# First input, first values and second modulation of a fused attention and expert layer re-ordered around the first heads

## The chip, the cores and the metric

The kernel runs on one core of one Trainium2 chip. The metric is the device time of one execution in microseconds (us). Later text names the engines as the profile does: PE is the matrix engine (PEld its weight loads), DVE the vector engine, ACT the scalar engine, POOL the GpSimd engine, and SP the engine that issues every DMA of this kernel. For this kernel a difference of about 0.2% (3.2 us) is what a measurement can tell from no change.

## What is computed

The reference is one transformer layer with a modulation (cut to what matters here; biases and the second half are shortened):

```python
x = L0_attn_x                                   # 8 x 512 x 256
mod = (silu(c) @ wmod).reshape(8, 6, 1, 256)
sa, ca, ga, sb, cb, gb = (mod[:, j] for j in range(6))
ga = (2 * (ga >= 0) - 1) * maximum(abs(ga), 0.25)      # gb the same
h = layernorm(x) * (1 + ca) + sa
q, k, v = h @ W_Q, h @ W_K, h @ W_V             # 16 heads of 128
x = x + ga * (softmax(mask(q k^T / sqrt(128))) v @ W_O)
h = layernorm(x) * (1 + cb) + sb
x = x + gb * expert_feed_forward(h)
```

The change touches the attention half only, and of that the preparation of the first batch and the first 14 of its 16 heads.

## The kernel before, in words

**Precision.** Every large product is made in three passes of rounded parts (`split_product`, L602 to L607): a tensor is kept as a rounded part (`_hi`) and the rest (`_lo`), and hi·hi, lo·hi and hi·lo are added up in PSUM. So each tensor that goes into a product needs one instruction that rounds it (on ACT) and one that subtracts (DVE or POOL).

**Order of work.** 8 batches of 16 heads make 128 steps; `walk` (L213) writes them out for every engine, each engine with its own `step` function, and the engines meet at semaphores alone. The instructions of an engine run in the order written. In step i of head h:

- PE (L717): the scores of head i, in four query tiles (t = 3, 2, 0, 1); then queries and keys of head i+1 (`queries_keys`, 12 matmuls of 512 columns); then the output projection of head i-3 (`project`), the weighted values of head i-2, and in odd steps the values of the next pair of heads (`values`, 24 matmuls of 256 columns).
- DVE (L553 on): adds the mask and takes the row maxima (four instructions, called the masks here), reciprocal (L566), the `_lo` parts of queries and keys (`qk_lo`), the 32x32 block transposes of the probabilities (L529, five instructions, called the turns), `z_lo`, and in odd steps the `_lo` part of the values (L585).
- ACT (L407 on): four exponentials, `qk_evacuate` for head i+1 (rounds queries and keys out of PSUM), `round_turned` for head i-1 (L382, waits for a DMA), `z_evacuate`, in odd steps the rounding of the values (L428), and in the first batch, at the end of chosen steps, one piece of weights or one pair of gates.
- POOL (L330 on): multiplies the probabilities by the reciprocal sums, stages the weights of head i+2 (L309, L311), splits the turned probabilities of head i-1 (L317), and in the first batch one piece of weights at the end of chosen steps.
- SP (L243 on): waits for all five turns of head i, stores the turned blocks to DRAM (L247), waits until they have landed, loads them back in four transfers (L253), and after that the other loads of the step.

**PSUM.** Scores use banks 0, 1 and 2; the values use banks 1 and 2 as well (`V_BANK`), so that the score tiles t = 2 and t = 1 of the following step wait until the values are evacuated (`v_split`). Bank 5 (`Z_BANK`) takes the weighted values, banks 6 and 7 the projections (`ACC_BANK`), and before the first head they take the transposed input.

**Weights of values and output.** Both are split in four pieces of 512 KB (`wv`, `wo`). They pass through one staging tile, `stage`: at the start the four pieces of `wv` are loaded; ACT rounds a piece (`weights_hi`, L400), POOL or DVE subtracts (`weights_lo`, L210); then SP loads the `wo` piece of the same number over it. When that happens is set by three tuples (L96 to L98). ACT and POOL treat piece k of `wv` in step `WV_AT[k]`; SP issues the load of `wo` piece k in step `WV_AT[k] + 1`, behind the stores and loads of that step; ACT and POOL treat that piece in step `WO_AT[k]`. SP's branch (L269 to L271) reads

```python
if h == WV_AT[k] + 1:
    sp.wait_ge(wv_split[k], 1)
    sp.dma_start(stage[:, k * CHUNK:(k + 1) * CHUNK], wo_d[:, k * CHUNK:(k + 1) * CHUNK])\
      .then_inc(wo_loaded[k], DMA_INC)
```

and ACT's, the last thing of its step, is `if h == WO_AT[k]: weights_hi(k, wo_loaded, wo_flat[0], wo_hi)`, whose first instruction waits for `wo_loaded[k]`. POOL's `weights_lo` of the same step, also the last there, waits for `wo_hi[k]`.

`GATES_AT` says in which steps PE spreads two of the eight gate rows over all partitions (`gates_to_all`, L664, into banks 1 and 2) and ACT copies them (L441); the score tiles t = 2 and t = 1 of the next step wait for the copies.

**Before the first head.** DVE measures and centres the input (L457, L469), POOL stages the first two heads' weights; PE makes the first modulation (shift and scale of the attention, L633), transposes the input (L614), then the second modulation (shift and scale of the feed-forward half) and the gates' product (L648); ACT evacuates the transposed input with shift and scale to `ht32` (L365) and rounds it (L371); DVE and POOL subtract (L477, L323); then the queries and keys of head 0 follow, with DVE bounding the gates (L508 to L516) at the same time. The values of the first pair come in step 1.

Of the kernel before, what the change touches and what calls it, by code (L numbers as in the profile page):

```python
# [72 lines left out]
def attention_layer(nc, shared, x, wqk_d, wv_d, wo_d, c_d, wmod_d, up_d, small, x1, p_dram):  # L73
# [22 lines left out]
    WV_AT = (0, 1, 3, 4)  # L96
    WO_AT = (2, 5, 6, 7)
    GATES_AT = (0, 2, 4, 6)  # L98

    with ExitStack() as ctx:  # L100
# [67 lines left out]
        ln_ready = sem("ln_ready")  # L168
        ln_psum = sem("ln_psum")
# [59 lines left out]
        def _(sp):  # L229
# [58 lines left out]
        def _(pool):  # L288
# [65 lines left out]
        def _(act):  # L354
# [35 lines left out]
            act.wait_ge(consts, 5)  # L390
            act.wait_ge(mod_ready, 1)
            ht_evacuate(0, (ACC_BANK, ACC_BANK + 1), 0, slice(0, 1))
            ht_round(0, 0)
            qk_evacuate(0)
            act.wait_ge(g8, 5)
            act.activation(gates8_parts[0], gates8, ACT.Copy).then_inc(g8_hi, 1)

            def weights_hi(k, loaded, dst, done):
                act.wait_ge(loaded[k], DMA_INC)
                act.activation(dst[:, k * CHUNK:(k + 1) * CHUNK], stage[:, k * CHUNK:(k + 1) * CHUNK],  # L400
                               ACT.Copy).then_inc(done[k], 1)

            def step(i, h, b, n, before, first=False, last=False):
# [21 lines left out]
                if h % 2:  # L425
                    for half in range(2):
                        act.wait_ge(v_psum, i + half)
                        act.activation(v[0][:, 2 * half:2 * half + 2, :].rearrange("p t n -> p (t n)"),  # L428
                                       psum[:, V_BANK[half], :], ACT.Copy).then_inc(v_hi, 1)
                if first:  # L430
                    for k in range(CHUNKS):
                        if h == WV_AT[k]:
# [5 lines left out]
                        if h == GATES_AT[k]:  # L438
                            for m in range(2):
                                act.wait_ge(gate_psum, 2 * k + m + 1)  # L440
                                act.activation(gates[:, 2 * k + m, :], psum[:, V_BANK[m], :], ACT.Copy)\  # L441
                                   .then_inc(gate_copied, 1)
# [9 lines left out]
        def _(dve):  # L452
# [39 lines left out]
            layer_norm_apply(0)  # L492

            def shift_and_scale(k, bank):
# [9 lines left out]
            dve.wait_ge(mod_psum, 2)  # L504
            shift_and_scale(1, 1).then_inc(mod_ready, 1)

            dve.wait_ge(mod_psum, 3)
            dve.tensor_copy(gates8, psum[0:B, 2, :]).then_inc(g8, 1)  # L508
            dve.wait_ge(g8, 1)
            dve.tensor_scalar(gates8s, gates8, 0.0, 2.0, ALU.is_ge, ALU.mult).then_inc(g8, 1)  # L510
            dve.scalar_tensor_tensor(out=gates8a, in0=gates8, scalar=-1.0, in1=gates8,
                                     op0=ALU.mult, op1=ALU.max).then_inc(g8, 1)
            dve.wait_ge(g8, 3)
            dve.tensor_scalar(gates8a, gates8a, GATE_MIN, None, ALU.max).then_inc(g8, 1)
            dve.wait_ge(g8, 4)
            dve.scalar_tensor_tensor(out=gates8, in0=gates8s, scalar=-1.0, in1=gates8a,  # L516
                                     op0=ALU.add, op1=ALU.mult).then_inc(g8, 1)
            qk_lo(0, 0)
            qk_lo(0, 1)
            dve.wait_ge(g8_hi, 1)  # L520
            dve.tensor_tensor(gates8_parts[1], gates8, gates8_parts[0], ALU.subtract).then_inc(g8_ready, 1)
# [25 lines left out]
            def step(i, h, b, n, before, first=False, last=False):  # L547
# [32 lines left out]
                if h % 2:  # L580
                    for half in range(2):
                        dve.wait_ge(v_hi, i + half)
                        out = v[1][:, 2 * half:2 * half + 2, :].rearrange("p t n -> p (t n)")
                        hi = v[0][:, 2 * half:2 * half + 2, :].rearrange("p t n -> p (t n)")
                        dve.tensor_tensor(out, psum[:, V_BANK[half], :], hi, ALU.subtract).then_inc(v_split, 1)  # L585
                if first and h == 0:
                    weights_lo(dve, 0, wv_hi, wv_flat, wv_split)
# [13 lines left out]
        def _(pe):  # L601
# [25 lines left out]
            def modulation(first_cols, bank):  # L627

                at = 0
# [6 lines left out]
                last.then_inc(mod_psum, 1)  # L636

            pe.wait_ge(c_act, 1)
            pe.wait_ge(wmod_loaded, DMA_INC)
            modulation((0, D), 0)  # L640
            pe.wait_ge(consts, 5)
            layer_norm_transposes(0, (ACC_BANK, ACC_BANK + 1))

            pe.wait_ge(wmod_rest_loaded, DMA_INC)
            modulation((3 * D, 4 * D), 1)
            for k in range(2):
                for c in range(DC):
                    last = pe.matmul(psum[0:B, 2, k * D:(k + 1) * D], act_c[:, c, :],  # L648
                                     wmod[:, c, (3 * k + 2) * D:(3 * k + 3) * D],
                                     start=(c == 0), stop=(c == DC - 1))  # L650
            last.then_inc(mod_psum, 1)

            pe.wait_ge(ht_split, DC)
            queries_keys(0, 0)
            pe.wait_ge(mod_ready, 2)
            pe.wait_ge(g8, 1)
# [10 lines left out]

            def scores(i, h, b, before, first):
# [36 lines left out]
            def values(i, pair, n):  # L705
                pe.wait_ge(s_masked, i * NT + NT)
                for t in range(NT):
                    for c in range(DC):
                        last = split_product(psum[:, V_BANK[t // 2], (t % 2) * 2 * P:(t % 2 + 1) * 2 * P],
                                             lambda s: hts[n][s][:, c, t * P:(t + 1) * P],  # L710
                                             lambda m: wv[m][:, pair, c, :], c == 0, c == DC - 1)
                    if t % 2:
                        last.then_inc(v_psum, 1)

            def step(i, h, b, n, before, first=False, last=False):
# [10 lines left out]
                if not first or h >= 3:  # L726
                    if first and h >= 3 and (h - 3) % (H // CHUNKS) == 0:
                        pe.wait_ge(wo_split[(h - 3) // (H // CHUNKS)], 1)
                    if h == 3:
                        pe.wait_ge(acc_gated, b + 1)  # L730
                    project(i - 3, (h - 3) % H)
                if not first or h >= 2:
                    if h % 2 == 0:
                        pe.wait_ge(v_split, i)
                    weighted_values(i - 2, h % 2)
                if h % 2:
                    if first and h // 2 % (PAIRS // CHUNKS) == 0:
                        pe.wait_ge(wv_split[h // 2 // (PAIRS // CHUNKS)], 1)
                    values(i, h // 2, n)
# [730 lines left out]
```

## Time and profile before

| | |
|---|---|
| time, median of 3 runs | 1580.48 us (1579.83 to 1580.79) |
| time of the profiled execution | 1576.89 us |
| its span, first to last instruction | 1574.8 us |
| mean granted clock of PE | 0.991 of full |
| busy share of the span | PE 97%, PEld 87%, DVE 66%, POOL 65%, ACT 57% |
| DMA moved | 220.58 MB, mean 140 GB/s |

The span and the time differ by 2.1 us, which lie outside the first and last instruction. A busy PE is not one at its peak, since matmuls overlap and their ends are modelled: how far PE got is read from the starts of its instructions. The granted clock is given as a share of full speed; 1.00 is 2.4 GHz and 0.50 is 1.2 GHz.

### The profile page before, as it was taken

Reading aid. Unit: us, or ns where it says so; the run is one execution under the profiler, and the core shown is the slowest. Engines: PE = TensorE matmul, PEld = TensorE weight load, DVE = VectorE, ACT = ScalarE, POOL = GpSimd, SP = SyncE. Lnnn points to the kernel's source line nnn. Section 1 sums busy time; section 2 is a strip of 40 time slices with the busy share of each in tenths; the row PEclk is TensorE's granted clock in tenths of the full one; section 3 lists DMA queues with packets and bytes.
Section 4 is the critical chain, followed back from the end, with each engine's and each line's share of the span. In section 5 each row is a group of like instructions: output and inputs, shape, how many; then the busy total and the mean of one; then the engine's idle time right before and its main releaser. Section 6 shows DMA issues by size and latency. Waiting matters only on the chain. (4 is left out here: it accounts for less than half of the span.)

```text
span 1574.8 us, 27504 instructions
## 1 busy us (share of the span) xinstructions
PE 1524.2 (97%) x9432; PEld 1371.1 (87%) x9432; DVE 1032.7 (66%) x2866; ACT 904.4 (57%) x1907; POOL 1028.8 (65%) x1007
## 2 busy tenths in 40 slices
PE   7899999999999999999999999999999868999998
PEld 5788988999999999999999999999999757888887
DVE  5676676767676766676667667766766555666543
ACT  4766656566656665556655665566666443444442
POOL 3996777777766777787768777866777623433432
PEclk9999999999999999999999999999999979999999
DMA  6554555444544444454455444544454431232221
GB/s 250 173 164 138 179 160 161 135 142 154 163 144 140 156 154 135 151 172 137 139 157 164 134 143 152 171 137 143 148 163 134 134 118 57 81 108 81 82 101 47
DMA packets 172573, 220.58 MB, mean 140 GB/s; under 512 B 12346, under 2 KB 168034, under 8 KB 172178
## 3 DMA queue, kind: packets, MB, share of 16 engines
q1 hardware_dynamic: 172434, 218.84, 44.0%
q8 instruction: 74, 1.21, 0.3%
q14 instruction: 65, 0.53, 0.1%
HBM read 126.42 MB, written 92.37 MB: 139 GB/s over the span
## 5 line engine op out<-in xcount | busy, mean ns | idle before, releaser
L330 POOL TENSOR_SCALAR probs<-probs,inv_sum 128x512 f32<-128x512 f32 (+3 forms) x512 | 262.9, 533 | 275.3 <-DVE inv_sum L566 275.3
L317 POOL TENSOR_TENSOR pt_lo<-pt_lo,pt_hi 128x1280 fp32r<-128x1280 f32 x128 | 378.5, 2957 | 26.7 <-ACT pt_hi L382 25.4
L407 ACT ACTIVATE probs<-probs,neg_max 128x512 f32<-128x512 f32 (+3 forms) x512 | 281.9, 552 | 178.6 <-DVE neg_max L553 178.6
L382 ACT ACTIVATE pt_hi<-pt_lo 128x1280 fp32r<-128x1280 f32 x128 | 163.1, 1274 | 146.8 <-DMA pt_lo<-p_dram 146.7
L529 DVE STREAM_TRANSPOSE blocks<-probs 128x384 f32<-128x384 f32 (+2 forms) x640 | 236.5, 415 | 6.7 <-POOL probs L330 5.9
L553 DVE CUSTOM_DVE_ANT_0 probs<-psum,mask 128x512 f32<-128x512 f32 (+3 forms) x512 | 220.6, 485 | 4.9 <-PE psum L605 4.2
L605 PE MATMUL psum<-ht_lo,ws_hi 128*128 128x512 f32 x512 | 202.3, 395 | 0.0
L605 PE MATMUL psum<-ht_hi,ws_lo 128*128 128x512 f32 x512 | 202.2, 395 | 0.0
L605 PE MATMUL psum<-ht_hi,ws_hi 128*128 128x512 f32 x512 | 202.1, 395 | 0.0
L535 DVE TENSOR_TENSOR z_lo<-psum,z_hi 128x512 fp32r<-128x512 f32 x128 | 88.4, 691 | 164.6 <-ACT z_hi L388 164.3
L605 PE MATMUL psum<-kt_hi,qt_hi 128*128 128x512 f32 (+3 forms) x512 | 169.8, 332 | 8.7 <-DVE v_lo L585 4.6
L311 POOL TENSOR_TENSOR ws_lo<-wqk,ws_hi 128x512 fp32r<-128x512 f32 x128 | 165.0, 1289 | 19.5 <-POOL ws_hi L309 4.5
L605 PE MATMUL psum<-pt_hi,v_hi 128*128 128x512 f32 (+3 forms) x512 | 166.0, 324 | 2.5 <-POOL pt_lo L317 2.5
L605 PE MATMUL psum<-pt_lo,v_hi 128*128 128x512 f32 (+3 forms) x512 | 166.4, 325 | 0.0
L605 PE MATMUL psum<-pt_hi,v_lo 128*128 128x512 f32 (+3 forms) x512 | 166.3, 325 | 0.0
L605 PE MATMUL psum<-kt_lo,qt_hi 128*128 128x512 f32 (+3 forms) x512 | 164.8, 322 | 0.0
L605 PE MATMUL psum<-kt_hi,qt_lo 128*128 128x512 f32 (+3 forms) x512 | 164.6, 322 | 0.0
L940 POOL TENSOR_TENSOR f_gated<-f_gated,f_wb 128x512 f32<-128x512 f32 x48 | 62.1, 1294 | 136.2 <-ACT f_gated L1015 136.2
L605 PE MATMUL psum<-wo_hi,z_hi 128*128 128x256 f32 x512 | 144.6, 282 | 4.9 <-DVE z_lo L535 4.9
L605 PE MATMUL psum<-wo_lo,z_hi 128*128 128x256 f32 x512 | 143.8, 281 | 0.0
L605 PE MATMUL psum<-wo_hi,z_lo 128*128 128x256 f32 x512 | 143.5, 280 | 0.0
L605 PE MATMUL psum<-wv_hi,ht_hi 128*128 128x256 f32 x512 | 141.8, 277 | 0.0
(169 smaller groups left out, 3937.9 us busy)
## 6 DMA issues: line engine op xcount, KB each, us to landing
p_dram<-blocks SPq DMA_DIRECT2D x128, 640.0 KB, 3.1
pt_lo<-p_dram SPq DMA_DIRECT2D x512, 160.0 KB, 3.0
f_wb<-w_dram SPq DMA_DIRECT2D x16, 768.0 KB, 5.1
xin<-in_x SPq DMA_DIRECT2D x8, 512.0 KB, 4.6
xres<-in_x SPq DMA_DIRECT2D x8, 512.0 KB, 5.4
x_dram<-y SPq DMA_DIRECT2D x8, 512.0 KB, 4.3
xin<-x_dram SPq DMA_DIRECT2D x8, 512.0 KB, 4.3
xres<-x_dram SPq DMA_DIRECT2D x8, 512.0 KB, 4.7
```

The source lines that it names most:

```text
L311: pool.tensor_tensor(ws[1][:], src, ws[0][:], ALU.subtract).then_inc(w_staged, 1)
L317: pool.tensor_tensor(flat[1], flat[1].bitcast(F32), flat[0], ALU.subtract).then_inc(pt_split, 1)
L330: pool.tensor_scalar(row, row, inv_sum[:, t:t + 1], 1.0, ALU.mult, ALU.mult).then_inc(p_norm, 1)
L382: act.activation(pt_hi[h % 2][:].rearrange("p r s q -> p (r s q)"), pt_lo[h % 2][:].bitcast(F32).rearrange("p r s q -> p (r s q)"), ACT.Copy)\
L407: act.activation(row, row, ACT.Exp, bias=neg_max[:, t:t + 1], scale=-1.0, accum_out=row_sum[:, t:t + 1]).then_inc(p_exp, 1)
L529: dve.transpose(blocks[:, :, first:first + 3 * (count - 1) + 1:3, :].rearrange("p c j q -> p j c q"), probs[:, at:at + count * P].rearrang ...
L535: dve.tensor_tensor(z[1][:], psum[:, Z_BANK, :], z[0][:], ALU.subtract).then_inc(z_split, 1)
L553: dve.tensor_tensor_reduce(out=probs[:, tile_at(t):tile_at(t + 1)], in0=psum[:, S_BANK[t], S_COL[t]:S_COL[t] + width], in1=mask[:, SEQ - w ...
L605: last = pe.matmul(out, stationary(s), moving(m), start=start and n == 0, stop=stop and n == len(PASSES) - 1, skip_group_check=skip)
L940: pool.tensor_tensor(gated[:, n % LAG, :], gated[:, n % LAG, :], wb[b % 2][:, n, :], ALU.mult)\
```

## The change

The first input is rounded by ACT straight out of PSUM, while DVE writes `ht32` from the same banks; the transposes go tile by tile behind the centring; POOL stages head 0's weights after the centring. Of the second modulation one half stays ahead of head 0 (into bank 5), the other goes behind step 0's queries and keys; the gates' product goes to step 1 (into bank 6), the DVE work on the gates to steps 1 to 3. The first values are made ahead of the scores of head 0, from a first `wv` piece that is loaded ahead of the rest of the modulation weights and split by ACT and POOL before step 0. The tuples for weight pieces and gates change. `v_evacuate`, `v_lo`, `gates_bounded`, `gates_rest` and `gates_product` are the old instructions as functions. Cut to its core, first the tuples, the loads (SP) and POOL:

```diff
-    WV_AT = (0, 1, 3, 4)
-    WO_AT = (2, 5, 6, 7)
-    GATES_AT = (0, 2, 4, 6)
+    WV_AT = (-1, 2, 5, 11)
+    WO_AT = (0, 4, 7, 13)
+    GATES_AT = (4, 6, 10, 12)
...
             sp.dma_start(wqk[:, 0:2, :], wqk_d[:, 0:2, :]).then_inc(wqk_loaded, DMA_INC)
-            sp.dma_start(wmod[:, :, 2 * D:], wmod_v[:, :, 2 * D:]).then_inc(wmod_rest_loaded, DMA_INC)
             for k in range(CHUNKS):
+                if k == 1:
+                    sp.dma_start(wmod[:, :, 2 * D:], wmod_v[:, :, 2 * D:]).then_inc(wmod_rest_loaded, DMA_INC)
                 sp.dma_start(stage[:, k * CHUNK:(k + 1) * CHUNK], wv_d[:, k * CHUNK:(k + 1) * CHUNK])\
                   .then_inc(wv_loaded[k], DMA_INC)
...
             pool.wait_ge(wqk_loaded, DMA_INC)
+            pool.wait_ge(ln_ready, 1)
             stage_weights(0, 0)
             pool.wait_ge(ht_hi, 1)
+            pool.wait_ge(ht32_ready, DC)
             pool.tensor_tensor(hts[0][1][:, 1, :], ht32[:, 1, :], hts[0][0][:, 1, :], ALU.subtract).then_inc(ht_split, 1)
+            weights_lo(pool, 0, wv_hi, wv_flat, wv_split)
             stage_weights(1, 1)
```

ACT ahead of step 0, and its addition inside the step:

```diff
             act.wait_ge(consts, 5)
+            weights_hi(0, wv_loaded, wv_flat[0], wv_hi)
             act.wait_ge(mod_ready, 1)
-            ht_evacuate(0, (ACC_BANK, ACC_BANK + 1), 0, slice(0, 1))
-            ht_round(0, 0)
+            act.wait_ge(ln_psum, DC)
+            for c in range(DC):
+                if c:
+                    act.wait_ge(ht32_ready, 1)
+                act.activation(hts[0][0][:, c, :], psum[:, ACC_BANK + c, :], ACT.Identity,
+                               bias=mod_t[:, c, 0:1], scale=mod_t[:, DC + c, 0:1])                   .then_inc((h_first, ht_hi)[c], 1)
             qk_evacuate(0)
-            act.wait_ge(g8, 5)
-            act.activation(gates8_parts[0], gates8, ACT.Copy).then_inc(g8_hi, 1)
+            v_evacuate(1)
...
+                if first and h == 3:
+                    act.wait_ge(g8, 5)
+                    act.activation(gates8_parts[0], gates8, ACT.Copy).then_inc(g8_hi, 1)
```

DVE ahead of step 0 (the second `shift_and_scale` and the bounding of the gates leave this place), and its additions inside the step:

```diff
             layer_norm_statistics(0)
-            layer_norm_apply(0)
...
+            dve.wait_ge(ln_rstd, 1)
+            for t in range(NT):
+                dve.tensor_scalar(xin[:, t, :], xin[:, t, :], mv[:, t, 0:1], rstd[:, t:t + 1],
+                                  ALU.subtract, ALU.mult).then_inc(ln_tile, 1)
+            dve.wait_ge(ln_tile, NT)
+            dve.sem_inc(ln_ready, 1)
             dve.wait_ge(mod_psum, 1)
             shift_and_scale(0, 0).then_inc(mod_ready, 1)
+            dve.wait_ge(mod_ready, 1)
+            dve.wait_ge(ln_psum, DC)
+            for c in (1, 0):
+                if c == 0:
+                    dve.wait_ge(h_first, 1)
+                dve.tensor_scalar(ht32[:, c, :], psum[:, ACC_BANK + c, :], mod_t[:, DC + c, 0:1], mod_t[:, c, 0:1],
+                                  ALU.mult, ALU.add).then_inc(ht32_ready, 1)
+            dve.wait_ge(ht32_ready, DC)
             ht_rest(0, 0, 0)
...
+            v_lo(1)
...
+                if first and h == 1:
+                    dve.wait_ge(mod_psum, 2)
+                    shift_and_scale(1, Z_BANK).then_inc(mod_ready, 1)
+                if first and h == 2:
+                    gates_bounded(1)
                 dve.wait_ge(p_exp, i * NT + NT)
                 dve.reciprocal(inv_sum[:], row_sum[:]).then_inc(sum_inv, 1)
...
-                if first and h == 0:
-                    weights_lo(dve, 0, wv_hi, wv_flat, wv_split)
+                if h % 2 and not (first and h == 1):
+                    v_lo(i)
+                if first and h == 1:
+                    gates_bounded(0)
+                if first and h == 2:
+                    gates_bounded(2)
+                if first and h == 3:
+                    gates_rest()
```

PE ahead of step 0, in the scores, and at the end of the step:

```diff
             pe.wait_ge(wmod_rest_loaded, DMA_INC)
-            modulation((3 * D, 4 * D), 1)
...
+            modulation((3 * D,), Z_BANK)
             pe.wait_ge(ht_split, DC)
             queries_keys(0, 0)
-            pe.wait_ge(mod_ready, 2)
-            pe.wait_ge(g8, 1)
+            pe.wait_ge(mod_ready, 1)
+            pe.wait_ge(wv_split[0], 1)
+            values(1, 0, 0)
...
                     if t in (2, 1):
-                        if h % 2 == 0 and not (first and h == 0):
+                        if first and h == 0:
+                            pe.wait_ge(v_split, 1 if t == 2 else 2)
+                        elif h % 2 == 0:
                             pe.wait_ge(v_split, before if t == 2 else i)
...
+                if first and h == 0:
+                    modulation((4 * D,), Z_BANK, DC * B).then_inc(mod_psum, 1)
+                if first and h == 1:
+                    gates_product()
-                if h % 2:
+                if h % 2 and not (first and h == 1):
...
                     values(i, h // 2, n)
```

In ACT's step the gates' copies also move ahead of the weight pieces. PE's transposes run tile by tile (each behind its own `ln_tile`), both halves of a tile together.

## Rows read from the trace of the kernel before

**Rows 1.** Waits of PE, 25.3 to 66 us: waiting, releaser, total, times, longest.
```profile
PE psum L605 <- DVE v_lo L585: 2.5, 1, 2.5
PE psum L605 <- ACT gates L441: 0.9, 1, 0.9
```

**Rows 2.** Stretches: length, busy (xcount) of PE PEld DVE ACT POOL, PEclk, DMA, GB/s.
```profile
45.56:48.55 2.99, 2.99 (x8) 2.30 (x7) 0.95 (x7) 2.49 (x9) 2.99 (x3) 0.50 0.92 229
36.82:39.60 2.78, 2.78 (x25) 2.73 (x24) 1.35 (x3) 2.06 (x8) 1.30 (x3) 1.00 0.79 204
64.00:100.00 36.00, 35.88 (x213) 31.26 (x212) 27.85 (x75) 26.69 (x58) 32.45 (x27) 1.00 0.55 170
```

**Rows 3.** Timeline of PE to head 0: start, duration, line, tiles [idle before <-releaser].
```profile
6.61 3.56 PE L633 MATMUL psum<-act_c,gates 128*128 128x8 f32 x16 [6.61 <-DMA gates<-in_wmod]
11.48 1.94 PE L614 MATMUL psum<-ident,xin 128*128 128x128 f32 x8 [1.31 <-DVE xin L469]
16.56 3.58 PE L648 MATMUL psum<-gates,act_c 128*8 128x256 f32 x8
...
21.09 0.63 PE L605 MATMUL psum<-ht_hi,ws_lo 128*128 128x512 f32 x1
21.52 0.45 PE L605 MATMUL psum<-ht_hi,ws_hi 128*128 128x512 f32 x1
...
22.03 0.40 PE L605 MATMUL psum<-ht_hi,ws_lo 128*128 128x512 f32 x1
```

**Rows 4.** Timeline of DVE and POOL ahead of head 0.
```profile
8.46 2.87 DVE L469 TENSOR_SCALAR xin<-xin,mv,rstd 128x256 f32<-128x256 f32 x4 [1.21 <-POOL rstd L302]
...
15.40 1.26 POOL L323 TENSOR_TENSOR ht_lo<-ht,ht_hi 128x512 fp32r<-128x512 f32 x1 [4.86 <-ACT ht_hi L371]
15.42 1.78 DVE L477 TENSOR_TENSOR ht_lo<-ht,ht_hi 128x512 fp32r<-128x512 f32 x1 [3.93 <-ACT ht_hi L371]
```

**Rows 5.** ACT's evacuations of 128x512 from PSUM at L365: ns min/median/max.
```profile
L365 ACT ACTIVATE ht<-psum,mod_t x18: 767/776/782, 12.7 to 1180.7; 128x512 f32<-128x512 f32 x18
```

**Rows 6.** Page, part 5: DVE subtracting from PSUM: busy, mean ns | idle before.
```profile
L535 DVE TENSOR_TENSOR z_lo<-psum,z_hi 128x512 fp32r<-128x512 f32 x128 | 88.4, 691 | 164.6 <-ACT z_hi L388 164.3
```

**Rows 7.** Timeline of DVE and ACT, steps 0 and 1: masks, turns, exponentials.
```profile
26.45 0.67 DVE L553 CUSTOM_DVE_ANT_0 probs<-psum,mask 128x512 f32<-128x512 f32 x1
...
31.85 1.08 DVE L529 STREAM_TRANSPOSE blocks<-probs 128x384 f32<-128x384 f32 x3
...
35.62 0.72 ACT L407 ACTIVATE probs<-probs,neg_max 128x512 f32<-128x512 f32 x1 [2.85 <-DVE neg_max L553]
```

**Rows 8.** Timeline of SP: loads of step 0, a wo load of step 2.
```profile
36.27 1.75 SPq L253 DMA_DIRECT2D pt_lo<-p_dram  x4
...
57.07 0.43 SPq L271 DMA_DIRECT2D stage<-in_wo  x1
```

**Rows 9.** DMA issues, KB, us to landing: stage at 57.07, xin at 1.25.
```profile
stage<-in_wo SPq DMA_DIRECT2D x1, 512.0 KB, 5.2
...
xin<-in_x SPq DMA_DIRECT2D x1, 512.0 KB, 3.9
```

**Rows 10.** Timeline of ACT, step 2: the first piece of wo.
```profile
53.07 1.06 ACT L400 ACTIVATE wo_hi<-stage 128x1024 fp32r<-128x1024 f32 x1 [0.70 <-DMA stage<-in_wo]
```

**Rows 11.** Timeline of PE, steps 0 to 2.
```profile
30.15 1.18 PE L664 MATMUL psum<-wo_lo,wo_hi 8*128 8x512 f32 x4
31.98 0.50 PE L605 MATMUL psum<-kt_hi,qt_hi 128*128 128x512 f32 x1 [0.66 <-DVE kt_lo L484]
...
34.01 0.45 PE L605 MATMUL psum<-ht_hi,ws_hi 128*128 128x512 f32 x1
...
36.82 0.32 PE L605 MATMUL psum<-wv_hi,ht_hi 128*128 128x256 f32 x1
...
40.50 0.50 PE L605 MATMUL psum<-kt_hi,qt_hi 128*128 128x512 f32 x1 [0.76 <-DVE kt_lo L484]
...
45.30 0.46 PE L605 MATMUL psum<-ht_hi,ws_hi 128*128 128x512 f32 x1
```

More of the change, by code:

```diff
@@ L424, in step @@
                     z_evacuate(i - 2)
-                if h % 2:
[L426 to L429, printed above, removed]
+                if h % 2 and not (first and h == 1):
+                    v_evacuate(i)
+                if first and h == 3:
+                    act.wait_ge(g8, 5)
+                    act.activation(gates8_parts[0], gates8, ACT.Copy).then_inc(g8_hi, 1)
                 if first:
                     for k in range(CHUNKS):
+                        if h == GATES_AT[k]:
+                            for m in range(2):
+                                act.wait_ge(gate_psum, 2 * k + m + 1)
+                                act.activation(gates[:, 2 * k + m, :], psum[:, V_BANK[m], :], ACT.Copy)\
+                                   .then_inc(gate_copied, 1)
                         if h == WV_AT[k]:
@@ L437, in step @@
                             weights_hi(k, wo_loaded, wo_flat[0], wo_hi)
[L438 to L442, printed above, removed]
             def tail():
@@ L518, in _, with v_lo @@
+            dve.wait_ge(ht32_ready, DC)
+            ht_rest(0, 0, 0)
             qk_lo(0, 0)
             qk_lo(0, 1)
-            dve.wait_ge(g8_hi, 1)
-            dve.tensor_tensor(gates8_parts[1], gates8, gates8_parts[0], ALU.subtract).then_inc(g8_ready, 1)
+            def v_lo(i):
+                for half in range(2):
+                    dve.wait_ge(v_hi, i + half)
+                    out = v[1][:, 2 * half:2 * half + 2, :].rearrange("p t n -> p (t n)")
+                    hi = v[0][:, 2 * half:2 * half + 2, :].rearrange("p t n -> p (t n)")
+                    dve.tensor_tensor(out, psum[:, V_BANK[half], :], hi, ALU.subtract).then_inc(v_split, 1)
@@ new lines, in _, with gates_bounded @@
+            v_lo(1)
+            def gates_bounded(part):
+                if part == 0:
+                    dve.wait_ge(mod_psum, 3)
+                    dve.tensor_copy(gates8, psum[0:B, ACC_BANK, :]).then_inc(g8, 1)
+                    dve.wait_ge(g8, 1)
+                    dve.tensor_scalar(gates8s, gates8, 0.0, 2.0, ALU.is_ge, ALU.mult).then_inc(g8, 1)
+                elif part == 1:
+                    dve.scalar_tensor_tensor(out=gates8a, in0=gates8, scalar=-1.0, in1=gates8,
+                                             op0=ALU.mult, op1=ALU.max).then_inc(g8, 1)
+                    dve.wait_ge(g8, 3)
+                    dve.tensor_scalar(gates8a, gates8a, GATE_MIN, None, ALU.max).then_inc(g8, 1)
+                else:
+                    dve.wait_ge(g8, 4)
+                    dve.scalar_tensor_tensor(out=gates8, in0=gates8s, scalar=-1.0, in1=gates8a,
+                                             op0=ALU.add, op1=ALU.mult).then_inc(g8, 1)
@@ L635, in modulation, with values @@
                         at += B
[L636 to L644, printed above, removed]
-            modulation((3 * D, 4 * D), 1)
[L646 to L654, printed above, removed]
-            pe.wait_ge(mod_ready, 2)
-            pe.wait_ge(g8, 1)
+                return last
+            def values(i, pair, n):
+                for t in range(NT):
+                    for c in range(DC):
+                        last = split_product(psum[:, V_BANK[t // 2], (t % 2) * 2 * P:(t % 2 + 1) * 2 * P],
+                                             lambda s: hts[n][s][:, c, t * P:(t + 1) * P],
+                                             lambda m: wv[m][:, pair, c, :], c == 0, c == DC - 1)
+                    if t % 2:
+                        last.then_inc(v_psum, 1)
             def gates_to_all(k):
@@ L666, in gates_to_all, with gates_product @@
                     last.then_inc(gate_psum, 1)
+            pe.wait_ge(c_act, 1)
+            pe.wait_ge(wmod_loaded, DMA_INC)
+            modulation((0, D), 0).then_inc(mod_psum, 1)
+            pe.wait_ge(consts, 5)
+            for t in range(NT):
+                pe.wait_ge(ln_tile, t + 1)
+                for c in range(DC):
+                    last = pe.transpose(psum[:, ACC_BANK + c, t * P:(t + 1) * P],
+                                        xin[:, t, c * P:(c + 1) * P], ident[:])
+                    if t == NT - 1:
+                        last.then_inc(ln_psum, 1)
+            pe.wait_ge(wmod_rest_loaded, DMA_INC)
+            modulation((3 * D,), Z_BANK)
+            pe.wait_ge(ht_split, DC)
+            queries_keys(0, 0)
+            pe.wait_ge(mod_ready, 1)
+            pe.wait_ge(wv_split[0], 1)
+            values(1, 0, 0)
+            def gates_product():
+                for k in range(2):
+                    for c in range(DC):
+                        last = pe.matmul(psum[0:B, ACC_BANK, k * D:(k + 1) * D], act_c[:, c, :],
+                                         wmod[:, c, (3 * k + 2) * D:(3 * k + 3) * D],
+                                         start=(c == 0), stop=(c == DC - 1))
+                last.then_inc(mod_psum, 1)
             def scores(i, h, b, before, first):
```

54 lines of the change are left out of this document (20 added, 34 removed).

## The prediction, made before the changed kernel was run

> **What bounds the kernel now.** I read PE's waits first, then the busy time by stretches, then the timelines of the first 66 us, engine by engine, because the diff changes nothing behind head 13. After 66 us PE is full: in 64 to 100 us it is busy 35.88 of 36.00 us [rows 2], and the table above gives 97% over the span. So whatever PE loses or gains in the first heads reaches the end unchanged, and work moved on other engines counts only if PE waits for it. Before 66 us the reader should see two things: PE's waits there, 2.5 us for the `_lo` part of the values and 0.9 us for the gates' copies [rows 1], and a stretch after the first of them (45.56 to 48.55 us) in which the granted clock is 0.50, that is 1.2 in place of 2.4 GHz [rows 2]. Those 2.99 us at half rate cost 1.5 us. Ahead of head 0 PE does the modulations and the gates' product in the path of the first queries and keys, and the first of those matmuls run at the low level as well: 0.63 us long and 0.43 apart at 21.09 and 21.52, 0.40 long at 22.03 [rows 3].
>
> **The front.** The first modulation ends at 6.61 + 3.56 = 10.17. The transposes (1.94) waited for the centring until 11.48 [rows 3]; the centring's four instructions took 2.87 beside POOL's staging [rows 4]. With the staging behind it the centring takes at most that. I take the centring as done by 10.17 (staging no longer beside it), so the transposes end at 12.1; the other bound is 1.3 later. Then ACT rounds the two halves from PSUM, 0.78 each [rows 5], to 13.7; DVE's two `ht32` instructions (0.69 each, the nearest row being [rows 6]) run beside them. The subtractions follow as before, the longer taking 1.78 [rows 4]: queries and keys of head 0 begin at 15.6, not behind the gates' product, which ends at 16.56 + 3.58 = 20.1 [rows 3]. The half modulation left there (half of 3.56) fits between 12.1 and 15.6. The remaining modulation weights are loaded one 512 KB piece later; at the 229 GB/s of [rows 2] that is 2.3 us, at worst 0.6 past the 1.7 us of slack. I take 0. Staging head 0's weights (POOL, at most two instructions of 1.3 us like the subtraction in [rows 4]) ends near 12.5 and is covered.
>
> The twelve matmuls of queries and keys take 2.8 us at full clock (36.82 - 34.01, [rows 11]). In the trace of before the rate came back at 21.6, 5.0 us after dense work began at 16.56 [rows 3]; with dense work from 15.6 that puts all twelve at 0.43, 5.1 us, to 20.7. (Bounds: 2.8 to 5.1.) Then the values, 2.78 [rows 2], to 23.5. POOL's split of the first `wv` piece begins at 15.6 and is twice as wide as the 1.26 us subtraction [rows 4], so 2.5: ready at 18.1, covered. The second half of the values is evacuated in 0.78 [rows 5] and subtracted in 0.69 [rows 6], with hand-offs to 25.1. Only then DVE starts the masks of head 0, which began at 26.45 [rows 7]. **So of the 4.5 us gained at the queries, 1.35 are left at the masks**; the rest is spent on the values, which leave step 1.
>
> **Step 0 to 2, where the change decides.** `WO_AT[0]` becomes 0 and `WV_AT[0]` becomes -1. SP therefore issues the load of `wo` piece 0 in step 0, and ACT waits for it at the end of its own step 0, ahead of the exponentials of head 1. (For pieces 1 to 3 SP is still one step ahead: steps 3, 6, 12 against 4, 7, 13.) But in step 0 SP must first wait for all five turns, store them, wait for the landing, and issue four loads. Before, the turns ended at 31.85 + 1.08 = 32.93 [rows 7] and the four loads went out from 36.27 for 1.75 us [rows 8]. All of it 1.35 earlier: loads from 34.9, the `wo` load at 36.7. In step 2 such a load, issued at 57.07 behind the same four loads, landed 5.2 us later [rows 8, 9]. Here it lands at 41.9. The quickest landing of such a size is `xin`'s 3.9 [rows 9], in an empty queue; that bound is 40.6. The Trainium skill's "DMA: Bandwidth & Descriptors", section "Anatomy of one DMA", fits another issue path with 2.0 us plus bytes over 436 GB/s; an estimate by that page is 3.2 us, landing at 39.9 and a sum lower by 2.0 than mine. The row decides.
>
> ACT rounds the piece in 1.06 [rows 10], to 43.0, and is free for the exponentials of head 1 only then, whereas the masks stand ready from about 31.6. Queued behind that wait on ACT: the exponentials, the rounding of queries and keys of head 2, the rounding of turned head 0; behind it on POOL (which waits for ACT's half of the piece) the products with the reciprocal sums. PE has the scores of head 1, queries and keys of head 2 and the gates' product to do (2.0 + 2.8 + at most 3.6) and stands still from about 37 us. Before, the scores of head 2 began 40.50 - 35.62 = 4.9 us after the first exponential of head 1 [rows 7, 11]: now at 47.9. There they waited 2.5 us [rows 1], which goes, since these values were evacuated before head 0; they take 34.01 - 31.98 = 2.0 [rows 11]. Queries and keys of head 3 begin at 49.9 in place of 45.30 [rows 11]: **+4.6 us**.
>
> **What else counts.** The clock: after some 10 us of standing still I expect the low level at the restart. Before it cost 1.5 us [rows 2]; a return 5.0 us after dense work [rows 3] would cost 2.5. Change 0 to +1.0, I take +0.5. The 0.9 us wait for gate copies [rows 1] goes from step 2: -0.9; gates now go to steps 4, 6, 10, 12, with ACT copying before it waits for weights; 0 to +0.9 may come back there, I take 0. The first spreading of the gates (1.18, [rows 11]) was done before 45.30 and is not now: +1.2. The moved half modulation and the gates' product run in time in which PE stands still anyway, and if they did not, at full clock they would cost half of 1.78 and of 3.58, 2.7 in all. DVE's gate instructions sit where it waits for ACT: 0. The other weight pieces lie in steps with PE full and at most one piece per step as before: 0; POOL comes out of the block late, and if the weights of head 4 are staged after 49.9 that is up to +1.
>
> Sum: 4.6 + 0.5 - 0.9 + 1.2 = **+5.4 us**. The profiled execution took 1576.89 (span 1574.8), 3.6 below the median of the runs; the difference is added to the median: 1580.48 + 5.4 = **1585.9 us**.
>
> **Rivals.** *The load is early enough (faster).* The block costs nothing if `wo` piece 0 is in by 31; then the scores of head 2 begin when PE is ready: head 1's scores at 31.98 - 1.35 = 30.6, plus 2.0, 2.8 and half of 3.58, at 37.2, and head 3's queries at 39.2, 6.1 ahead. With the low clock gone (-1.5), -0.9 and +1.2 this is -7.3: 1573.2. Each us of landing after 31 costs one. The break-even would be a landing near 36.5, before the load can be issued (36.7) unless the turns end sooner. The order in the code speaks against it; for it speaks only that my timeline of the first step is worked out, not seen. Chance 0.09. *The block is there but cheaper (same).* The clock returns early at the front (-2.3) or the load lands after 3.9 (-1.3): +1.8 to +3.1, about 1583.0. Chance 0.17. *POOL becomes the bound as well.* Its products, staging and splits start after 43, and gate copies wait as in step 2: +1 and +0.9 and the upper clock, about 1588.3. Chance 0.12, for its rows in the first steps show it with little to spare. My forecast has 0.62.
>
> **How the numbers follow.** About 0.2% (3.2 us) is what a measurement of this kernel tells from no change. Slower by more: forecast and POOL case, 0.74. Within: the cheap block, 0.17. Faster: 0.09. The range runs from 1582.0 (the cheap block with most of its gains) to 1588.5 (the upper bounds together); it leaves out the fast rival and the tails.
>
> **What would show it.** In the changed profile: queries and keys of head 0 from 15.6 and the masks of head 0 from 25.1; ACT idle from about 29 until its `wo` rounding near 42, with that transfer named as releaser; PE idle some 10 us ahead of the scores of head 2, then a stretch with clock 0.50; no wait of PE for the values in step 2. I am wrong if ACT's `wo` rounding starts before 36, if the idle time lies elsewhere, or if PE loses time again after 66 us.

## The result, and the profile after

Over 20 runs each, the kernel before took 1579.11 us (median) and the changed kernel 1584.92 us: ratio 1.0042, 95% interval 1.0030 to 1.0053, that is 4.7 to 8.4 us slower. The forecast was 1585.9 us, slower. The profiled execution of the changed kernel took 1585.03 us, against 1576.89 of the profiled one before. PE's busy share is the same 97%, on the page of the changed kernel:

```profile
span 1583.2 us, 27510 instructions
...
PE 1528.8 (97%) x9432; PEld 1377.5 (87%) x9432; DVE 1032.6 (65%) x2867; ACT 903.7 (57%) x1906; POOL 1032.2 (65%) x1008
```

Where the time went is read best by one mark per head: when its queries and keys begin on PE. Their difference to before, in us:

| head | 0 | 1 | 2 | 3 | 4 | 5 | 7 | 11 | 15 | 31 |
|---|---|---|---|---|---|---|---|---|---|---|
| after - before | -4.39 | -1.48 | +0.11 | **+5.68** | +1.96 | +3.40 | +5.10 | +4.71 | +6.79 | +5.71 |

The front gains 4.4 us, all of it is gone by head 2, and head 3 is 5.7 us late. Of this 3.7 us come back by head 4, because the kernel before has its low clock, its second spreading of the gates and its wait for their copies there. Later waits and the spreadings still due lose it again, and from head 26 on the delay stays at 5.7; that heads 3 and 31 show nearly the same number is chance. PE's timeline of the changed kernel answers to [rows 3, 11] (columns as there):

```profile
6.61 3.55 PE L681 MATMUL psum<-act_c,gates 128*128 128x8 f32 x16 [6.61 <-DMA gates<-in_wmod]
10.01 1.95 PE L712 MATMUL psum<-ident,xin 128*128 128x128 f32 x8
12.12 1.88 PE L681 MATMUL psum<-act_c,gates 128*128 128x8 f32 x8 [0.17 <-DMA gates<-in_wmod]
15.68 0.80 PE L654 MATMUL psum<-ht_hi,ws_hi 128*128 128x512 f32 x1 [1.69 <-POOL ht_lo L328]
...
20.97 0.28 PE L654 MATMUL psum<-wv_hi,ht_hi 128*128 128x256 f32 x1
...
23.80 0.40 PE L654 MATMUL psum<-kt_hi,qt_hi 128*128 128x512 f32 x1
...
28.59 0.95 PE L681 MATMUL psum<-act_c,gates 128*128 128x8 f32 x8
30.77 0.50 PE L654 MATMUL psum<-kt_hi,qt_hi 128*128 128x512 f32 x1 [1.23 <-DVE kt_lo L500]
...
37.21 1.89 PE L730 MATMUL psum<-gates,act_c 128*8 128x256 f32 x8
47.30 0.79 PE L654 MATMUL psum<-kt_hi,qt_hi 128*128 128x512 f32 x1 [8.20 <-DVE kt_lo L500]
...
50.98 0.63 PE L654 MATMUL psum<-ht_hi,ws_hi 128*128 128x512 f32 x1
```

The transposes no longer wait for the centring, the queries of head 0 begin at 15.68 in place of about 20.1, the values run from 20.97 ahead of the scores at 23.80. Then, in front of the scores of head 2, PE stands still for 8.20 us. PE's waits to 70 us, and the one above 0.5 us in 70 to 220 us, answer to [rows 1] (waiting, releaser, total, times, longest):

```profile
PE psum L654 <- DVE kt_lo L500: 9.4, 2, 8.2
PE psum L681 <- DMA gates<-in_wmod: 6.8, 2, 6.6
PE psum L654 <- POOL ht_lo L328: 1.7, 1, 1.7
PE psum L654 <- DVE v_lo L541: 1.2, 1, 1.2
...
PE psum L654 <- DVE v_lo L541: 1.2, 1, 1.2
```

The wait is put down to DVE's `kt_lo`, but DVE itself was waiting for ACT. The timelines of ACT, SP, DVE and POOL in the changed kernel show where it starts; they answer to [rows 4, 7, 8, 10]:

```profile
28.79 0.60 ACT L383 ACTIVATE kt_hi<-psum 128x512 fp32r<-128x512 f32 x1
41.49 1.06 ACT L398 ACTIVATE wo_hi<-stage 128x1024 fp32r<-128x1024 f32 x1 [12.10 <-DMA stage<-in_wo]
...
34.84 2.08 SPq L256 DMA_DIRECT2D pt_lo<-p_dram  x4
36.96 0.43 SPq L274 DMA_DIRECT2D stage<-in_wo  x1
...
8.46 1.38 DVE L518 TENSOR_SCALAR xin<-xin,mv,rstd 128x256 f32<-128x256 f32 x4 [1.21 <-POOL rstd L305]
25.23 0.68 DVE L597 CUSTOM_DVE_ANT_0 probs<-psum,mask 128x512 f32<-128x512 f32 x1
58.70 2.55 DVE L559 SCALAR_TENSOR_TENSOR xres<-y 8x512 f32<-8x512 f32 x1
69.41 2.63 DVE L565 TENSOR_TENSOR wo_lo<-xres,wo_lo 8x512 fp32r<-8x512 f32 x1
...
57.72 2.98 POOL L320 TENSOR_TENSOR pt_lo<-pt_lo,pt_hi 128x1280 fp32r<-128x1280 f32 x1 [0.19 <-ACT pt_hi L388]
...
68.56 2.94 POOL L320 TENSOR_TENSOR pt_lo<-pt_lo,pt_hi 128x1280 fp32r<-128x1280 f32 x1
```

The masks of head 0 began only 1.22 us earlier than before. ACT then does nothing for 12.10 us, from 29.39 to 41.49, and the releaser is the load of `wo` piece 0, which SP issued at 36.96, behind the four loads of the turned blocks. It landed after 4.5 us, as the DMA issues of 36.9 to 37.3 us in the changed kernel say, against 5.2 in [rows 9]:

```profile
stage<-in_wo SPq DMA_DIRECT2D x1, 512.0 KB, 4.5
```

Busy time by stretches of the changed kernel (columns as in [rows 2]):

```profile
15.68:20.97 5.29, 5.29 (x13) 4.13 (x13) 0.69 (x1) 0.60 (x1) 2.32 (x1) 1.00 1.01 434
30.77:34.12 3.35, 3.35 (x12) 3.11 (x13) 2.04 (x6) 0.00 (x0) 1.76 (x2) 0.56 0.45 168
47.30:50.98 3.68, 3.68 (x12) 3.39 (x13) 3.08 (x8) 0.81 (x2) 3.53 (x3) 0.50 0.48 178
64.00:100.00 36.00, 33.54 (x204) 29.02 (x204) 31.03 (x75) 23.77 (x53) 29.83 (x30) 1.00 0.46 140
...
1280.00:1320.00 40.00, 30.66 (x134) 25.55 (x135) 20.91 (x50) 15.79 (x21) 12.38 (x7) 0.78 0.28 99
```

The scores of head 1 (30.77) and head 2 (47.30) ran near the low level of the clock, 1.2 GHz, and took 3.35 and 3.68 us against 2.03 in [rows 11]. In 64 to 100 us PE is busy 33.54 of 36.00 us, 35.88 before [rows 2]: it loses a little again after 66 us. The last row lies in the feed-forward half, which the diff doesn't touch. The two profiled executions differ there too (granted clock 0.78 here; the same 40 us of the kernel before ran at 0.87), which is why the spans are 8.4 us apart while head 31 is only 5.71 late. I therefore read each profile by the delay of head 31 and use the medians for the kernel's time.

### The profile page after: what moved, and what is told of

Read it like the earlier page. It is cut to its first block and busy times, and to the rows that moved or that the text cites. A ratio compares the mean times of both kernels' runs of the same rounds, so it can differ in the third digit from the quotient of the medians.

```text
span 1583.2 us, 27510 instructions
## 1 busy us (share of the span) xinstructions
PE 1528.8 (97%) x9432; PEld 1377.5 (87%) x9432; DVE 1032.6 (65%) x2867; ACT 903.7 (57%) x1906; POOL 1032.2 (65%) x1008
## 3 DMA queue, kind: packets, MB, share of 16 engines
q8 instruction: 74, 1.21, 0.3%
```

## The experiments

**Theory A:** the loss is ACT's wait for a load that is issued in the same step, at the end of a long round trip; without it the rest of the change would gain. **Theory B:** the loss lies in the other moves (the values ahead, the gates over later heads), and the wait is hidden or nearly so. Numbers of head 31 below are its start minus that of the kernel before, in us, from one trace each; ratios are to the kernel before, measured beside it. The numbers of head 31 also hold what no edit touches: PE's wait for `v_lo` in step 18 does not occur in the changed kernel and in experiment 1, took 0.51 us in the kernel before and 1.61 us in experiment 6. So differences of up to some 1.6 us between two of them decide nothing.

**1. The load issued ahead of step 0**, everything else as changed:

```diff
+            sp.wait_ge(wv_split[0], 1)
+            sp.dma_start(stage[:, 0:CHUNK], wo_d[:, 0:CHUNK]).then_inc(wo_loaded[0], DMA_INC)
...
-                        if h == WV_AT[k] + 1:
+                        if k and h == WV_AT[k] + 1:
```

> The changed kernel with one edit: SP issues the load of wo piece 0 ahead of step 0, as soon as the first wv piece is split, and not behind the stores and loads of step 0. The order of work on ACT stays as it is. Theory A (ACT's wait for that load in step 0 is the whole loss): ACT's idle time ahead of its first wo rounding falls from 12.1 us to under 1 us, the scores of head 2 begin when PE is ready, at about 39 us in place of 47.3, and the low clock behind them goes (another 2 us); the queries of head 31 move 10 us earlier, so the kernel is 4 to 5 us faster than before (about 1574.6, ratio 0.997). Theory B (the spread modulation, gates and pieces cost PE time elsewhere): ACT's idle time moves to another wait and the time stays within 2 us of the changed kernel, ratio 1.003 to 1.005.

Measured: 1576.16 us, ratio 0.9989 (0.9978 to 1.0000). ACT's timeline of this kernel has the rounding with no idle time ahead of it:

```profile
29.34 1.05 ACT L400 ACTIVATE wo_hi<-stage 128x1024 fp32r<-128x1024 f32 x1
```

Head 31 goes from +5.71 to -0.24, so the wait is worth 5.95 us by the trace (by the two ratios 0.0053, or 8.4 us, with some 2.5 us of uncertainty). Theory A has the cause right, but its gain of 4 to 5 us over the kernel before is not shown: the interval reaches 1.0000. Head 4 is 6.65 us early and head 31 only 0.24. Some 2.4 us of this difference are no loss, since the kernel before has spread the gates twice by head 4 and this one not yet. The rest is lost in new waits of PE (this kernel, first to 70 us, then 70 to 220 us) and at the low clock; the two `kt_lo` waits and the stretch at 30.82 lie ahead of head 4 and had made its lead smaller:

```profile
PE psum L656 <- DVE kt_lo L502: 2.4, 2, 1.2
PE psum L656 <- DVE v_lo L543: 1.6, 1, 1.6
...
PE psum L656 <- DVE v_lo L543: 1.2, 1, 1.2
PE psum L656 <- ACT gates L453: 0.8, 1, 0.8
```

```profile
30.82:33.94 3.12, 3.12 (x13) 2.93 (x13) 2.05 (x6) 0.81 (x2) 2.97 (x3) 0.61 0.40 151
92.59:96.20 3.61, 3.61 (x13) 3.32 (x14) 1.97 (x9) 2.54 (x8) 2.03 (x1) 0.55 0.57 182
```

One suspect stands in DVE's and POOL's timelines of this kernel, a gate instruction of 8 rows that takes 2.86 us and ends 0.54 us after POOL's subtraction:

```profile
49.77 2.86 DVE L561 SCALAR_TENSOR_TENSOR xres<-y 8x512 f32<-8x512 f32 x1
...
49.13 2.96 POOL L322 TENSOR_TENSOR pt_lo<-pt_lo,pt_hi 128x1280 fp32r<-128x1280 f32 x1
```

**2. `wo` piece 0 rounded one step later**, its load still issued in step 0:

```diff
-    WO_AT = (0, 4, 7, 13)
+    WO_AT = (1, 4, 7, 13)
```

> The changed kernel with WO_AT = (1, 4, 7, 13): only ACT's and POOL's place of wo piece 0 moves, from step 0 to step 1; the load stays where it is and lands near 41.5. Theory A: ACT meets that wait behind the rounding of the turned head 0, which itself ends near 41, so 0 to 1.5 us of wait is left and the kernel comes out 3 to 5 us faster than before (1574 to 1576). Theory B: no better than the changed kernel.

Measured: 1576.49 us, ratio 0.9993 (0.9982 to 1.0004), head 31 at -1.87. ACT's timeline:

```profile
40.71 1.06 ACT L398 ACTIVATE wo_hi<-stage 128x1024 fp32r<-128x1024 f32 x1 [0.42 <-DMA stage<-in_wo]
```

The load may stay where it is; one step between issue and wait takes ACT's idle time from 12.10 to 0.42 us. The ratios don't part this from the early load, so the distance from issue to wait is enough to mend the loss. Theory A's gain of 3 to 5 us is not there: PE waits 2.36 us for POOL's `pt_lo` in step 2 and 2.43 us for `kt_lo` in step 3.

**3. The wait alone, in the kernel before:**

```diff
-    WO_AT = (2, 5, 6, 7)
+    WO_AT = (0, 5, 6, 7)
+    LOAD_AT = (0, 2, 4, 5)
...
-                        if h == WV_AT[k] + 1:
+                        if h == LOAD_AT[k]:
```

In ACT's step the rounding of `wo` was also moved behind the copies of the gates.

> The kernel before with nothing of the change but the wait: wo piece 0 is loaded in step 0 and rounded at the end of ACT's step 0, behind the gates' copies. Theory A: the exponentials of head 1 begin some 9 us later (near 44.4 in place of 35.6), the 2.5 us wait for the values and the 0.9 us one for the gates shrink by 2 to 3 us in all; the kernel is 6 to 8 us slower than before (ratio 1.004 to 1.005). Theory B: the wait by itself is absorbed, 0 to +2 us.

Measured: 1581.75 us, ratio 1.0029 (1.0017 to 1.0042), head 31 at +4.91, head 3 at +6.61. ACT's and PE's timelines repeat the picture of the changed kernel:

```profile
42.11 1.06 ACT L401 ACTIVATE wo_hi<-stage 128x1024 fp32r<-128x1024 f32 x1 [9.51 <-DMA stage<-in_wo]
...
47.92 0.80 PE L606 MATMUL psum<-kt_hi,qt_hi 128*128 128x512 f32 x1 [8.35 <-DVE kt_lo L485]
```

This one edit makes most of the slow-down. Theory B, which gave it 0 to 2 us, falls; Theory A's 6 to 8 us was too much for the 4.91 of the trace (the interval is 2.7 to 6.6 us).

**4. PE kept busy during the wait:** behind the gates' product, 30 matmuls whose results nobody reads.

```diff
+                    for _ in range(30):
+                        pe.matmul(psum[:, ACC_BANK + 1, :], wv[0][:, 0, 0, 0:P],
+                                  wv[0][:, 0, :, :].rearrange("p c n -> p (c n)"), start=True, stop=True)
```

> The changed kernel with 30 more matmuls of 512 columns behind the gates' product of step 1, into a bank that nobody reads before it is begun anew: 7 us of work that fills most of the 8.2 us in which PE waits ahead of the scores of head 2; the wait stays. If the standing still is what lowers the clock, the scores of head 2 and queries of head 3 run at 2.4 GHz and take 4.8 us in place of 6.8: 2 us faster than the changed kernel (ratio to before 1.002 to 1.003). If the clock falls for another reason, the time stays that of the changed kernel (1.0042). Matmuls that don't fit would show as a later start of the scores of head 2 than 47.3.

Measured: 1583.09 us, ratio 1.0033 (1.0020 to 1.0047), head 31 at +8.49. It was meant to price the low clock and missed: the matmuls ended at 43.70, PE still waited 2.65 us, and the clock fell all the same. The stretches of the wait and of the scores of head 2:

```profile
43.70:46.35 2.65, 0.00 (x1) 0.00 (x0) 2.24 (x6) 2.20 (x4) 2.58 (x6) 1.00 0.00 0
46.35:49.92 3.57, 3.56 (x12) 3.29 (x13) 2.96 (x8) 0.81 (x2) 3.42 (x3) 0.52 0.49 181
```

**5. The gates worked out from PSUM**, on top of 1. DVE's chain keeps its values in PSUM, so that each instruction reads one operand from there and one from SBUF, and is done by step 2 (six instructions become four):

```diff
-                    dve.scalar_tensor_tensor(out=gates8, in0=gates8s, scalar=-1.0, in1=gates8a,
-                                             op0=ALU.add, op1=ALU.mult).then_inc(g8, 1)
+                    dve.scalar_tensor_tensor(out=g_in, in0=g_abs, scalar=2.0 * GATE_MIN, in1=gates8s,
+                                             op0=ALU.max, op1=ALU.mult).then_inc(g8, 1)
...
-                dve.tensor_tensor(gates8_parts[1], gates8, gates8_parts[0], ALU.subtract).then_inc(g8_ready, 1)
+                dve.tensor_tensor(gates8_parts[1], g_in, gates8_parts[0], ALU.subtract).then_inc(g8_ready, 1)
```

> e1_load_ahead, with the DVE work on the gates written so that each instruction has one operand in PSUM and one in SBUF, in four instructions in place of six, in the same two steps and the last of them in step 2 in place of 3. In e1 two of the gates' instructions with both operands in SBUF took 2.1 and 2.9 us beside POOL (0.67 in the kernel before, POOL idle), one ahead of the reciprocal of head 2, one ahead of the masks of head 3. Theory A (these long instructions hold up the chain): each takes about 0.7 us, the 1.15 us wait for the keys of head 3 goes, the 1.55 us wait for the values in the scores of head 4 shrinks to under 0.5; 2 to 3 us faster than e1 (ratio to before about 0.997). Theory B (those waits come from the stores and loads of the turned blocks): the waits stay and the time is that of e1 (0.999).

Measured: 1574.46 us, ratio 0.9972 (0.9957 to 0.9987), head 31 at -5.37. DVE's and POOL's timelines:

```profile
42.38 0.68 DVE L560 SCALAR_TENSOR_TENSOR psum<-psum,y 8x512 f32<-8x512 f32 x1
47.20 0.64 DVE L566 TENSOR_TENSOR wo_lo<-psum,wo_lo 8x512 fp32r<-8x512 f32 x1
...
40.84 2.97 POOL L322 TENSOR_TENSOR pt_lo<-pt_lo,pt_hi 128x1280 fp32r<-128x1280 f32 x1 [0.65 <-ACT pt_hi L390]
```

Beside POOL the gate instructions now take 0.64 to 0.68 us: the one at 42.38 beside the same subtraction as before, the one at 47.20 beside a shorter one (46.90 to 48.20). The `kt_lo` wait ahead of the scores of head 3 falls from 1.15 to 0.22, and the `v_lo` wait of head 6 (1.20) and the gates' wait (0.77) with its stretch at the low clock are gone: 5.1 us by the trace, 0.0017 (2.7 us) by the ratios, whose intervals overlap. The edit also ends the chain a step earlier and moves ACT's rounding of the gates forward, so how much the place of the operands is worth by itself is not shown. The `v_lo` wait of head 4 stays at 1.51, so its cause isn't the gates; what it is stays open.

**6. The whole modulation at the front and the gates' product in step 0**, on top of 5:

```diff
-            modulation((3 * D,), Z_BANK)
+            modulation((3 * D, 4 * D), Z_BANK).then_inc(mod_psum, 1)
...
-                    modulation((4 * D,), Z_BANK, DC * B).then_inc(mod_psum, 1)
-                if first and h == 1:
```

> e5 with both halves of the second modulation ahead of head 0 again (PE stands 1.7 us there) and the gates' product in step 0, where PE waits 1.2 us for the keys of head 1 behind the half modulation. If that wait, behind matmuls of 8 columns, is what lowers the clock for the scores of head 1 (3.1 us in place of 2.0), the 1.9 us of product fills it and the clock stays: queries of head 0 start at most 0.3 us later, those of head 2 1.5 to 2 us earlier than in e5; ratio 0.995 to 0.997. If the clock falls all the same, the time is that of e5.

Measured: 1573.95 us, ratio 0.9972 (0.9960 to 0.9984), the same as 5; head 31 at -2.49, with the wait of 1.61 us in step 18 in it. The clock stayed up at the scores of head 1, as it did in 2 and 4 without this edit, so the gates' product is not shown to be the reason; and the queries of head 0 began 1.18 us later, because the longer modulation waits for its weights, and PE waited 1.7 us each for `kt_lo` and `pt_lo` in step 2: given back.

**7. Matmuls that only keep PE at work ahead of head 0**, on top of 6: two ahead of the modulations, four ahead of the second modulation and three behind it.

```diff
+            pe.wait_ge(consts, 5)
+            for _ in range(2):
+                pe.matmul(psum[:, 1, :], ident[:], mask[:], start=True, stop=True)
...
+            pe.wait_ge(wv_hi[0], 1)
+            busy(4)
...
+            busy(3)
```

> e6 with matmuls whose result nobody reads where PE stands still ahead of head 0: two of 512 columns in f32 before the first modulation, four and three in fp32r before and behind the second. If activity in those gaps raises the clock early, the transposes take 1.0 in place of 1.95 us and the twelve matmuls of head 0 2.8 in place of 5.2; the queries of head 1 begin 2 to 3.3 us earlier than in e6 and the ratio is 0.993 to 0.996. If the second modulation (8 columns a matmul) lets it fall again, only the transposes gain, 0 to 1 us.

Measured: 1573.28 us, ratio 0.9966 (0.9951 to 0.9981), head 31 at -6.95. PE's timeline: the transposes are no faster, but the twelve matmuls of head 0 take 2.77 us in place of 5.29.

```profile
10.01 1.95 PE L715 MATMUL psum<-ident,xin 128*128 128x128 f32 x8
...
16.39 0.40 PE L654 MATMUL psum<-ht_hi,ws_hi 128*128 128x512 f32 x1
...
19.16 0.28 PE L654 MATMUL psum<-wv_hi,ht_hi 128*128 128x256 f32 x1
```

This is the fastest version, ahead of both kernels; from 5 and 6 the intervals don't part it.

**8. The first values back in step 1**, on top of 1:

```diff
-            pe.wait_ge(wv_split[0], 1)
-            values(1, 0, 0)
...
-                if h % 2 and not (first and h == 1):
+                if h % 2:
```

Their evacuation (ACT) and split (DVE) go back with them.

> e1_load_ahead with the values of the first pair back in step 1, their evacuation too. If making them ahead of the scores of head 0 is a gain, the 2.5 us wait for the values and the low clock behind it come back in the scores of head 2 and the kernel is 1 to 3 us slower than e1; if it only moves 2.8 us of PE work ahead of the first masks, the masks of head 0 start 4 us earlier and the time is that of e1 or up to 1 us less.

Measured: 1576.40 us, ratio 0.9988 (0.9975 to 1.0001), head 31 at -1.80, the same as 1. The `v_lo` wait of head 2 is back (1.24 us), and head 0's masks no longer wait for the values: making them ahead of the scores neither gains nor loses what can be measured.

## Why the prediction was right

The forecast named the cause, its place and its size: ACT's `wo` rounding "near 42" came at 41.49, PE stood idle ahead of the scores of head 2 (8.20 us, some 10 forecast), the queries of head 3 began at 50.98 (49.9 forecast), and the sum was +5.4 against +5.71 at head 31 and +5.8 between the medians. The base of the forecast, 1580.48, lay 1.4 us above the median of 20 runs. Experiments 1 to 3 show the cause. Term by term (the kernel before and the one after, head 3 on):

| term | forecast | measured |
|---|---|---|
| scores of head 2, then queries of head 3, at full clock | +4.6 | 47.30 + 2.03 - 45.30 = +4.0 |
| low clock behind the wait, less that of before | +0.5 | 1.65 + 0.3 - 1.5 = +0.45 |
| gates' wait of before, gone | -0.9 | -0.92 |
| spreading of the gates, not yet done | +1.2 | +1.18 |
| waits of PE in later steps | 0 | 2.91 - 1.56 = +1.35 |
| rest, put down to no row | | -0.4 |
| sum | +5.4 | +5.7 |

- **The front** held: queries of head 0 at 15.6 forecast and 15.68 measured, all twelve matmuls at the low clock (5.29 us), masks at 25.1 and 25.23. The twelve are in part luck: in experiments 2 and 4, where PE has the same instructions up to there, they took 4.43 and 4.39 us. The centring took 1.38 without POOL's staging beside it, 2.87 before [rows 4].
- **The landing** was taken as 5.2 us and took 4.5; the issue was taken at 36.7 and came at 36.96. The errors went opposite ways. The estimate by the Trainium skill's "DMA: Bandwidth & Descriptors", section "Anatomy of one DMA", was 3.2 us. The measured 4.5 lies above it; the page's figure is for another issue path, and this load stood behind four others, so the two are not at odds.
- **The clock behind the wait** cost 1.95 us (1.65 at the scores of head 2 and 0.3 at the queries of head 3, 3.09 us from 50.98 in place of 2.8), where I had taken 2.0, between 1.5 and 2.5. Not foreseen was the first fall, at the scores of head 1 (3.35 us in place of 2.03); it cost nothing, because ACT's wait covered it. Once the wait is gone nothing covers it (experiment 1: 3.12 us).
- **"DVE's gate instructions ... 0"** failed. I priced them as short and lying in idle time; beside POOL's subtraction they took 2.55 and 2.63 us, ahead of the masks. What that cost in the changed kernel no run shows by itself; experiment 5 shows what it costs, together with the longer chain, once the wait is gone.
- **"I am wrong if ... PE loses time again after 66 us"**: it does, by three `v_lo` waits, 1.21 in step 4, 1.20 in step 6 and 0.50 in step 24. The kernel before lost 1.56 there in waits of its own (0.33, 0.51 and 0.72 in steps 12, 18 and 24). I had put these waits at nothing, so the sum came out right partly by cancelling: +1.35 here against -0.6 in the first term and -0.4 in the rest.
- **The fast rival** was right in direction, wrong in size: -7.3 forecast with the load early, -0.24 measured by the trace and -1.6 by the medians of experiment 1. It assumed that nothing is late behind the wait; the waits listed under experiment 1 are. The kernel before had such waits already: [rows 1] leave out the first line of their view, which stands below the list. **POOL as the bound**: not seen; no wait of PE to 220 us is put down to POOL but `ht_lo` at the front. **The cheap block** had a slip in its sum: the landing after 3.9 us alone gives 5.4 - 1.3 = +4.1, which lies outside its +1.8 to +3.1; the lower end needs both gains.

```profile
PE psum L605 <- DVE kt_lo L484: 2.9, 3, 1.5
```

## What to carry to other kernels

On an engine that works in order, put the wait for a load at least one step behind its issue, and count in that distance every transfer that the issuing queue must finish first; 12 us of ACT idle came from this alone. Price a moved instruction in its new neighbourhood, on the engine it shares an access with, and not by its row in the old place. A gain at the front of a pipeline is worth only what the first late hand-off behind it leaves, so follow one mark per step through the trace until the difference is steady.

## What was not expected of the hardware

**DVE and POOL shut each other out.** A DVE instruction that reads both operands from SBUF and finds a POOL two-operand subtraction running ended some 0.55 us after that one, whenever it had started: in the changed kernel at 58.70 + 2.55 = 61.25 against 57.72 + 2.98 = 60.70, and at 72.04 against 71.50; in experiment 1 at 52.63 against 52.09. The kernel before had it already: in [rows 4] DVE's `ht_lo` ends at 17.20, 0.54 behind POOL's at 16.66, and its gate instructions, in DVE's and POOL's timelines of the kernel before, show an instruction of this size alone (0.68) and one beside POOL (26.53 against 25.98):

```profile
22.39 0.68 DVE L516 SCALAR_TENSOR_TENSOR xres<-y 8x512 f32<-8x512 f32 x1
25.09 1.44 DVE L521 TENSOR_TENSOR wo_lo<-xres,wo_lo 8x512 fp32r<-8x512 f32 x1
...
24.70 1.28 POOL L311 TENSOR_TENSOR ws_lo<-wqk,ws_hi 128x512 fp32r<-128x512 f32 x1
```

So in these rows DVE waits for the end of the POOL instruction and doesn't share with it: a price I could have read there. It can also go the other way. In the changed kernel both halves of `ht_lo` start at 13.82, DVE's takes 0.69, and POOL's is the one that is held up, with 1.81 in place of 1.26 [rows 4]. DVE's and POOL's timelines of the changed kernel:

```profile
13.82 0.69 DVE L493 TENSOR_TENSOR ht_lo<-ht,ht_hi 128x512 fp32r<-128x512 f32 x1
...
13.82 1.81 POOL L328 TENSOR_TENSOR ht_lo<-ht,ht_hi 128x512 fp32r<-128x512 f32 x1 [1.77 <-ACT ht_hi L414]
```

With one operand in PSUM it ran beside POOL in 0.64 to 0.68 (experiment 5). The Trainium skill's "GPSIMD Engine Reference", section 1, "Specifications", says that the two engines share SBUF interfaces, with contention for DVE instructions with two SBUF inputs; the rows agree, and show the contention here as a wait of up to a whole instruction.

**The clock fell after little.** In the changed kernel the level was low (0.56) at 30.77, after 0.95 us of 8-column matmuls and 1.23 us of standing still; in experiment 4 (0.52) after a wait of 2.65 us; in experiment 1 (0.55) behind the 8-row gate matmuls and a wait of 0.77. In experiments 2, 4 and 8 it stayed at 1.00 at the scores of head 1. Up to there PE has the same instructions in the changed kernel and in experiments 1, 2, 4 and 5, with the same wait (1.22 to 1.23). The level fell in the changed kernel, 1 and 5 (0.56, 0.61, 0.58), where the twelve matmuls of head 0 had taken 5.3 us, and stayed in 2 and 4, where they had taken 4.4. So these instructions alone don't fix it, and one trace doesn't show what an edit does to it. Why these differ wasn't settled. And the granted clock reads 1.00 for 15.68 to 20.97, while the matmuls there ran at half rate: at the very start the column can't be trusted, the spacing of the matmuls can.
